# Chebyshev and last products of a graph network: the adjacency as the moving float32r operand, two-part features as weights

### What does this kernel compute?

```python
# layer 2: Chebyshev, K = 4
terms = [x, L @ x]
for _ in range(2, K):
    terms.append(2.0 * (L @ terms[-1]) - terms[-2])
out = jnp.einsum('kni,kio->no', jnp.stack(terms, axis=0), weight)
...
# layer 3
Ax = A @ x
outer = 0.01 * jnp.sum(x * Ax, axis=1, keepdims=True)
out = 1.0 - 0.1 * x - outer
...
x = _layernorm(x + layer(x, adj, ...), axis=-1)   # after each layer
```

### What was edited?

The roles of the operands are swapped in the four passes. The features become the stationary operand, as two parts (`hi` and `lo`, 64 columns each, so 128) of type float32r. The adjacency becomes the moving operand, 512 columns to a matmul: 8 column chunks of 512 make the 4096 outputs, each in one PSUM bank, in two groups of four banks for each pass (the last pass ends in groups of 2, 1 and 1). Since the moving operand then has to be float32r too, the fp8 adjacency is widened to float32r in every pass, 2048 elements at a time, into a ring of five slots: 64 slots a pass, 256 in all, of which ScalarE takes 7 of every 16 and VectorE 9. A bank then holds the sum transposed, with `hi` and `lo` on separate partitions; ScalarE moves it to SBUF (`move_sums`), and TensorE turns it back and adds the parts with a product against a folded identity, after the product of the features with the layer's weights went into the same bank (`join`). VectorE splits the result into `hi` and `lo`. The work ahead of the passes loses `products_u` and the three casts. The normalisations of layer 2 and layer 3 are spread over the slots in chunks of four tiles.

```diff
...
+        SLOTS = 5
+        ring = sb("ring", [P, SLOTS, N // 2], F32R)
+        b_2 = sb("b_2", [P, T, F])
+        rhs = sb("rhs", [P, T, 2, F], F32R)
+        x2_tr = sb("x2_tr", [P, TP * P])
+        moved = sb("moved", [P, 2, 512])
...
+        w2_d = low_part[8][:, 0:K * 2 * F].rearrange("p (k o) -> p k o", k=K)
+        fold = low_part[8][:, K * 2 * F:K * 2 * F + 2 * F].rearrange("p (m f) -> p m f", m=2)
+        scratch = big[:, T * F:2 * T * F].rearrange("p (t f) -> p t f", f=F)
+        prod = low[:, starts[8] - 12 * F:starts[8] - 8 * F].rearrange("p (a f) -> p a f", f=F)
+        square_4 = low[:, starts[8] - 8 * F:starts[8]].rearrange("p (a f) -> p a f", f=F)
...
+        GROUP_BANKS = [(0, 1, 2, 3), (4, 5, 6, 7)] * (K - 1) + [(0, 1, 2, 3), (4, 5), (6,), (7,)]
+        GROUP_PASS = [0, 0, 1, 1, 2, 2, 3, 3, 3, 3]
+        GROUP_AT = [0]
+        for banks in GROUP_BANKS:
+            GROUP_AT.append(GROUP_AT[-1] + T * len(banks) // 4)
+        ALL_SLOTS = GROUP_AT[-1]
+        GROUP_OF = [g for g, banks in enumerate(GROUP_BANKS) for _ in range(T * len(banks) // 4)]
+
+
+        CHUNKS = [(g, q, c) for g, banks in enumerate(GROUP_BANKS) for q, c in enumerate(banks)]
+        JOIN_AT = [GROUP_AT[g + 1] + 4 + 2 * q for g, q, c in CHUNKS]
+        MOVE_AT = [GROUP_AT[g + 1] + SLOTS + 2 * q for g, q, c in CHUNKS]
+        READ_AT = [at + SLOTS + 1 for at in JOIN_AT]
+
+        NORM_AT = [READ_AT[m] + q for m, (g, q, c) in enumerate(CHUNKS) if GROUP_PASS[g] >= K - 2]
+
+        def on_act(n):
+            return n % 16 in (1, 3, 5, 7, 9, 11, 13)
+
+        def slot_rows(n):
+
+            g = GROUP_OF[n]
+            rows = 4 // len(GROUP_BANKS[g])
+            j0 = (n - GROUP_AT[g]) * rows
+            return range(j0, j0 + rows)
+
+        def slot(n):
+            return ring[:, (n + 2) % SLOTS, :].rearrange("p (a c) -> p a c", a=len(slot_rows(n)))
+
+        def slot_source(n):
+            rows, banks = slot_rows(n), GROUP_BANKS[GROUP_OF[n]]
+            return adj8[:, rows[0]:rows[-1] + 1, 512 * banks[0]:512 * (banks[-1] + 1)].bitcast(FP8)
...
+            chain.do(nc.gpsimd.tensor_tensor(fold[:, 1, :], ident[:, 0:F], ident[:, F:2 * F], ALU.add))
+            chain(nc.gpsimd.tensor_scalar(fold[:, 0, :], fold[:, 1, :], 2.0, None, ALU.mult))
+            pool.wait_ge(w2_loaded, 2 * K * 16)
+            chain(nc.gpsimd.tensor_tensor(w2_d[:, 2, :], w2_d[:, 2, :], w2_d[:, 0, :], ALU.subtract))
+            chain.do(nc.gpsimd.tensor_tensor(w2_d[:, 3, :], w2_d[:, 3, :], ident[:, :], ALU.add))
+            pool.sem_inc(folds_ready, 1)
...
+            def convert(n):
+                wait_for_slot(act, n)
+                nc.scalar.activation(slot(n), slot_source(n), ACT.Copy).then_inc(conv_act, 1)
...
+            def move_sums(m):
+
+                g, q, c = CHUNKS[m]
+                act.wait_ge(slot_used, GROUP_AT[g + 1])
+                if m >= 2:
+                    act.wait_ge(joined, m - 1)
+                nc.scalar.activation(moved[:, m % 2, :], bank[c][:, :], ACT.Copy).then_inc(sums_moved, 1)
...
+            for n in range(SLOTS, ALL_SLOTS + 40):
+                for m in range(len(CHUNKS)):
+                    if n == MOVE_AT[m]:
+                        move_sums(m)
+                    i = m - 2 * (T // 4)
+                    if i >= 0 and n == NORM_AT[i] + 3:
+                        square_chunk(i, feat if i < 8 else b_2)
+                    if i >= 0 and n == NORM_AT[i] + 5:
+                        root_chunk(i)
+                if n < ALL_SLOTS and on_act(n):
+                    convert(n)
...
-            def spmm_part(it, n, w, jt0, jt1):
...
-            def products_u(k):
...
+            def use_slot(n):
+
+                g = GROUP_OF[n]
+                p, banks, rows = GROUP_PASS[g], GROUP_BANKS[g], slot_rows(n)
+                if n == GROUP_AT[g] and 1 <= p < K - 1:
+                    pe.wait_ge(lo_ready, GROUPS + (T // 4) * (p - 1) + banks[-1] + 1)
+                if n == GROUP_AT[g] and p == K - 1:
+                    pe.wait_ge(bank_read, banks[-1] + 1)
+                if banks[0] == 0:
+
+                    j = rows[0]
+                    if p == 0 and j % 8 == 0:
+                        pe.wait_ge(lo_ready, j // 8 + 1)
+                    if p >= 1 and j % 4 == 0:
+                        pe.wait_ge(lo_ready, GROUPS + (T // 4) * (p - 1) + j // 4 + 1)
+                if on_act(n):
+                    pe.wait_ge(conv_act, sum(on_act(m) for m in range(n + 1)))
+                else:
+                    pe.wait_ge(conv_dve, sum(not on_act(m) for m in range(n + 1)))
+                for a, j in enumerate(rows):
+                    for b, c in enumerate(banks):
+                        last = nc.tensor.matmul(bank[c][:, :], rhs[:, j, :, :].rearrange("p e f -> p (e f)"),
+                                                slot(n)[:, a, 512 * b:512 * (b + 1)], start=(j == 0), stop=(j == T - 1))
+                last.then_inc(slot_used, 1)
+
+            def join(m):
+
+                g, q, c = CHUNKS[m]
+                p = GROUP_PASS[g]
+                pe.wait_ge(sums_moved, m + 1)
+                for k in range(2):
+                    if p < K - 1:
+                        nc.tensor.matmul(bank[c][:, k * P:(k + 1) * P], x2_tr[:, (2 * c + k) * P:(2 * c + k + 1) * P], w2_d[:, p + 1, :],
+                                         start=True, stop=False, skip_group_check=True)
+                    for a in range(2):
+                        last = nc.tensor.matmul(bank[c][:, k * P + a * F:k * P + (a + 1) * F], moved[:, m % 2, (2 * k + a) * P:(2 * k + a + 1) * P],
+                                                fold[:, 0 if p < K - 2 else 1, :], start=(p == K - 1), stop=True, skip_group_check=True)
+                last.then_inc(joined, 1)
...
+            def convert(n):
+                wait_for_slot(dve, n)
+                v.tensor_copy(slot(n), slot_source(n)).then_inc(conv_dve, 1)
...
+                if b == GROUPS:
+                    convert(0)
+                    convert(2)
+                if 3 <= b:
+                    j = b - 3
+                    dve.wait_ge(hi_ready, j + 1)
+                    v.tensor_tensor(rhs[:, 8 * j:8 * j + 8, 1, :], bank[7 - 2 * (j % 2)][:, :].rearrange("p (t f) -> p t f", f=F),
+                                    rhs[:, 8 * j:8 * j + 8, 0, :].bitcast(F32), ALU.subtract).then_inc(lo_ready, 1)
...
-            def new_pair(p, k, scale, dst):
...
+            def split_sums(m, part):
+
+                g, q, c = CHUNKS[m]
+                hi, lo = rhs[:, 4 * c:4 * c + 4, 0, :], rhs[:, 4 * c:4 * c + 4, 1, :]
+                if part == 0:
+                    dve.wait_ge(joined, m + 1)
+                    if c < 4:
+                        dve.wait_ge(slot_used, GROUP_AT[g + 1] + 4 * c + 4)
+                    chain(v.tensor_copy(hi, sums_of(c)))
+                    if GROUP_PASS[g] == 0:
+                        chain(v.tensor_copy(b_2[:, 4 * c:4 * c + 4, :], sums_of(c)))
+                else:
+                    chain.wait()
+                    v.tensor_tensor(lo, sums_of(c), hi.bitcast(F32), ALU.subtract).then_inc(lo_ready, 1)
+
+            def norm_chunk(i, src, dst, part):
+
+                c = i % 8
+                val, st = src[:, 4 * c:4 * c + 4, :], stat[:, 4 * c:4 * c + 4]
+                if part == 0:
+                    chain.wait()
+                    chain(v.tensor_reduce(st, val, AX_X, ALU.add))
+                if part == 1:
+                    chain.wait()
+                    v.scalar_tensor_tensor(val, bcast(st, F), -1.0 / F, val, ALU.mult, ALU.add).then_inc(centred, 1)
+                if part == 2:
+                    dve.wait_ge(squared, 2 * GROUPS + i + 1)
+                    v.tensor_reduce(st, square_4[:, i % 2 * 4:i % 2 * 4 + 4, :], AX_X, ALU.add).then_inc(var_ready, 1)
+                if part == 3:
+                    dve.wait_ge(std_ready, 2 * GROUPS + i + 1)
+                    chain.do(v.reciprocal(st, root[:, 4 * c:4 * c + 4]))
+                    return v.tensor_tensor(dst[:, 4 * c:4 * c + 4, :], val, bcast(st, F), ALU.mult)
+
+            def x3_chunk(m, part):
+
+                g, q, c = CHUNKS[m]
+                x3, hi, lo = feat[:, 4 * c:4 * c + 4, :], rhs[:, 4 * c:4 * c + 4, 0, :], rhs[:, 4 * c:4 * c + 4, 1, :]
+                if part == 0:
+                    dve.wait_ge(joined, m + 1)
+                    v.tensor_tensor(x3, sums_of(c), b_2[:, 4 * c:4 * c + 4, :], ALU.subtract).then_inc(bank_read, 1)
+                if part == 1:
+                    dve.wait_ge(bank_read, c + 1)
+                if part in (1, 2, 4):
+                    norm_chunk(c, feat, feat, {1: 0, 2: 1, 4: 2}[part])
+                if part == 6:
+                    chain(norm_chunk(c, feat, feat, 3))
+                if part == 7:
+                    chain.wait()
+                    if c < 4:
+                        dve.wait_ge(slot_used, GROUP_AT[g + 1] + 4 * c + 4)
```

(202 more changed lines are left out.)

60 lines of the change are left out of this document (7 added, 53 removed).

### What did one profiled run look like?

The page is one execution under the profiler, slowest core; times in us unless marked ns, Lnnn a source line. Parts: engine busy times, 40 slices in busy tenths (PEclk is TensorE's granted clock), DMA queues, the critical chain, the costliest instruction groups (busy, mean ns, idle before and its releaser), DMA issues.

```text
span 1232.6 us, 45167 instructions
## 1 busy us (share of the span) xinstructions
PE 908.9 (74%) x19644; PEld 878.3 (71%) x19644; DVE 979.2 (79%) x1262; ACT 723.3 (59%) x362; POOL 183.7 (15%) x323
## 2 busy tenths in 40 slices
PE   3777775466666676655667657673899999999998
PEld 3767773366666676655667657673599999999998
DVE  5999986899998999999999999998444354344755
ACT  4777773889998699986999869992500000000000
POOL 0444440330004600037000340000000000000000
PEclk8888887779997778986988868987899999999999
DMA  8999971301001000010010100100000000000000
GB/s 283 392 406 417 405 316 45 131 3 53 20 3 71 2 35 39 3 71 2 8 66 3 71 2 3 41 3 1 1 2 2 2 2 2 2 2 2 10 14 14
DMA packets 21904, 91.01 MB, mean 74 GB/s; under 512 B 11248, under 2 KB 11504, under 8 KB 12528
## 3 DMA queue, kind: packets, MB, share of 16 engines
q1 hardware_dynamic: 20848, 88.35, 18.4%
q10 hardware_dynamic: 896, 0.20, 0.1%
HBM read 86.31 MB, written 2.23 MB: 72 GB/s over the span
## 4 chain that ended last, share of the span: by engine, by line
issue 34%; PE 31%; DVE 16%; POOL 8%; DMA 8%; ACT 1%; ACTq 0%; POOLq 0%; DVEq 0%; SPq 0%
PE bank L695 27%; DMA big<-in_adj_dram 7%; DVE big L908 4%; DVE big L787 4%; DVE mask L917 2%; DVE big L917 2%; POOL r_h L289 1%; DVE mask L908 1%; POOL g_val L277 1%; POOL g_val L279 1%; POOL g_val L274 1%; POOL g_val L273 1%; POOL r_h L293 1%; POOL aux L280 1%; PE bank L651 1%
## 5 line engine op out<-in xcount | busy, mean ns | idle before, releaser
L522 ACT ACTIVATE big<-big,cols 128x4096 fp8e4<-128x4096 f32 x152 | 551.0, 3697 | 58.5 <-PE bank L669 55.7
L669 PE MATMUL bank<-aux,big 128*128 128x54 bf16 x6656 | 233.7, 195 | 220.8 <-DVE big L908 217.8
L669 PEld LDWEIGHTS bank<-aux,big 128*128 128x128 fp8e4 x6656 | 214.6, 102 | 231.3 <-issue 231.3
L695 PEld LDWEIGHTS bank<-big,adj 128*128 128x128 fp8e4 x4096 | 337.9, 98 | 3.0 <-issue 2.9
L695 PE MATMUL bank<-big,adj 128*128 128x192 bf16 x4096 | 338.2, 246 | 2.4 <-issue 2.4
L908 DVE TENSOR_TENSOR big<-big,adj 128x1024 int32<-128x1024 int32 x208 | 271.5, 1327 | 1.3 <-ACT big L522 1.3
L468 ACT ACTIVATE root<-stat,epsc 128x8 f32<-128x8 f32 (+2 forms) x21 | 6.3, 300 | 337.7 <-DVE stat L1055 259.8
L677 PE MATMUL bank<-aux,adj 128*128 128x54 bf16 x4096 | 173.7, 199 | 0.0
L629 PE MATMUL bank<-aux,big 128*128 128x64 bf16 x3072 | 117.2, 208 | 52.9 <-POOL aux L398 52.9
L629 PEld LDWEIGHTS bank<-aux,big 128*128 128x128 fp8e4 x3072 | 114.2, 108 | 56.2 <-issue 56.2
L787 DVE TENSOR_SCALAR_CACHE_REDUCE big<-big 128x2048 uint8<-128x2048 f32 x64 | 145.7, 2278 | 7.8 <-issue 4.8
(11 more groups left out here) (152 smaller groups left out, 548.0 us busy)
## 6 DMA issues: line engine op xcount, KB each, us to landing
big<-in_adj_dram SPq DMA_DIRECT2D x64, 1024.0 KB, 6.9
big<-scratch_rows SPq DMA_DIRECT2D x7, 2048.0 KB, 7.3
big<-scratch_rows SPq DMA_DIRECT2D x4, 512.0 KB, 4.0
feat<-in_x_dram SPq DMA_DIRECT2D x2, 512.0 KB, 5.4
scratch_x<-big SPq DMA_DIRECT2D x4, 256.0 KB, 3.2
big<-scratch_x SPq DMA_DIRECT2D x1, 1024.0 KB, 5.1
out_dram<-feat SPq DMA_DIRECT2D x7, 128.0 KB, 2.0
scratch_rows<-big SPq DMA_DIRECT2D x8, 16.0 KB
```

The lines of the kernel that those rows point to most:

```text
L522: nc.scalar.activation(mask[k % RING].bitcast(FP8), s_row[e], ACT.Sigmoid, bias=k_cur[:, k:k + 1], scale=STEP, saturate=False).then_inc(cm ...
L669: last = nc.tensor.matmul(bank[SUM_BANKS[e][it // PER_BANK]][:, c0:c0 + C3], m8[:, it * P:(it + 1) * P], g[:, jt, e, :, :].rearrange("p q ...
L695: last = nc.tensor.matmul(bank[SP_BANKS[it % ring]][:, 0:3 * F], adj8[:, jt, it * P:(it + 1) * P].bitcast(FP8), parts_of[:, w, jt, :, :].r ...
```

### How long did it take before?

| | |
|---|---|
| time, median of 3 runs | 1235.27 us (1233.35 to 1235.6) |
| profiled execution: its time / its span | 1234.35 / 1232.6 us |
| TensorE busy, share of the span | 908.9 us, 74% |
| VectorE busy | 979.2 us, 79% |
| ScalarE busy | 723.3 us, 59% |
| four adjacency products of layers 2 and 3 | from 886 to 1227 us of the span |
| mean granted TensorE clock | 0.88 of full speed |

### Faster or slower?

New time over old: 0.9531, so faster.

The kernel after the change takes 1177.72 us (median of four, 1174.82 to 1179.73) beside 1235.43 us for the kernel before: the ratio is 0.9531, with a 95% interval from 0.9502 to 0.9561.

What follows compares the result with a forecast made beforehand. TensorE was taken to bound the four products, with ScalarE and VectorE close behind after the change; passes 281 us instead of 341. The sum 1235 - 60 - 6 + 1 gave about 1170 us, between 1130 and 1225.

Steps and rivals of the forecast that it cites:

- A float32r column costs what a bf16 column does: Matmuls of the four passes: 512 columns at 0.43 ns take 220 ns, so 225 us in all, 56 a pass.
- The joins cost 38 us: Small float32 matmuls on TensorE in the passes: some 1.2 us a join, 38 us for 32, in order with the rest.
- the forecast's 141 ns: Price in the joins: a small float32 matmul of 128 columns or fewer takes about 141 ns each of two instructions.
- The widening is the second limit: Passes: ScalarE about 240 us with its other work; VectorE about 176 for 144 slots plus 65 for splits and norms.
- 18 us of stalls: Passes: three engines near 240 to 265 us, in step through five slots, add 18 us, giving 281 instead of 341.
- About 6 us gained ahead of the passes: Ahead of the passes: products and casts leave the chain, for a gain of about 6 us.
- The tail is longer by 1 us: End of the kernel, behind the passes: predicted 1 us longer than before.
- The two ways of ending slower: Rivals for the passes: a dearer float32r column, about 1430 us, or slower VectorE widening, about 1285; chance of slower 0.16.
- float32r was not priced as float32: Rival: float32r columns at float32 cost make 1024 matmuls 498 us, time about 1430 us; no chance of its own given.
- VectorE's widening did not fall to single rate: Rival: VectorE widening copies at 2.28 us make its work 394 us, time about 1285 us; no chance of its own.

### Why was the prediction right, and where it was not?

The forecast was 1170 us between 1130 and 1225, and faster. The measured time is 1178. The main cause of the gain is that TensorE, which bounds the four products, streams two thirds of the columns (1024 x 512 in place of 4096 x 192) at about the same price a column. With the widening cut to almost nothing the matmuls still stood 0.2267 us apart, and with half the columns to a matmul the kernel took 1134.4 us, 43 us less: the columns set the time, not the widening. The matmuls went from 338 us to 232. Of these 106 us the joins take back 39 and the stalls 17; 2 us of gaps of before are gone, and the passes gain 52 (340.7 to 288.2 us). The start of the passes came 8 us earlier, and the end of the kernel takes 6 us longer: 1232.6 to 1178.0 us of span.

Point by point:

- *A float32r column costs what a bf16 column does, 225 us for all.* This was an estimate that no row of before could bear out, and the whole forecast hung on it. It measured 232 us: 0.443 ns a column, against 0.43. The Trainium skill's page "FP8 and Floating Point Precision" (TensorE Precision Notes) says that true float32 takes four passes through the array, and the reduced form reads the 4 bytes and truncates. The runs agree with the four passes: the same matmuls in float32 stood 0.86 us apart, 3.8 times as far, and the kernel took 1813.5 us. That the reduced form truncates, no run here shows.
- *The joins cost 38 us, in order on TensorE.* They cost some 40: 24 of 1.37 us and 8 of 0.92. That the sum came so close is luck. A join is twelve small matmul instructions, eight in the last pass, and at the forecast's 141 ns for one they would be 50 us. The 141 ns were an eighth of the 1.13 us that the trace of before lists for eight such instructions in a row, up to the recorded end of the last one; their starts are 112 ns apart.
- *The widening is the second limit: about 240 us for ScalarE and for VectorE.* With half the columns the passes took 246 us, with ScalarE busy 225 and VectorE 218. A widening copy of 2048 elements took 1.22 us on VectorE, 174 us for its 144 (the forecast has 176, while its price of 2.4 us for 4096 elements gives 173). The Trainium skill's page "VectorE: DVE Perf Modes" (Side-by-side) has 1224 ns for 2048 bf16 elements at two a cycle, and the trace agrees, with an fp8 source and a 4-byte result.
- *18 us of stalls, because three engines of near equal load go in step through five slots.* The size was right (17 us), the reason for much of it was not. VectorE stood still in its own order: the read of a chunk of sums overwrites features that TensorE still needs, and until TensorE has used them VectorE widens nothing, so the ring runs dry. With four such reads moved four to six slots later, and nothing else changed, the passes were 7 us shorter and the kernel took 1167.5 us. The diff had the wait in it (on `slot_used`, ahead of the split); the forecast did not follow it. Of the other 10 us, 1.7 are the first 3.6 us of the passes, in which the granted clock was at half; the forecast had no term for that. The rest was not taken apart further; by the chain of waits most of it lies in the last two passes, behind VectorE's split and norm instructions. With the widening cut to almost nothing, 5 us of the 17 were still there, the half clock among them.
- *About 6 us gained ahead of the passes.* It was 8 in the profiled executions. The layers ahead, which are the same, ended 3 us later in that execution (the division of the attention sums began at 854.6 instead of 851.6 us), so the shorter chain itself gave about 11, nearly twice the term.
- *The tail is longer by 1 us.* This term was the one that missed: it is 6 us longer. The last chunk is now 512 rows at once instead of 256, goes through a move, a join, and the whole norm, and its move stands on ScalarE behind a square that waits for VectorE: the move started 2.6 us after the last matmul ended. With the widening cut to almost nothing it started 0.2 us after, the join took 1.1 us instead of 2.0, at full clock instead of half, and 3.3 of the 6 us were gone.

The two ways of ending slower did not come about: float32r was not priced as float32, and VectorE's widening did not fall to single rate (1.22 us, not 2.28).

### What carries over to other kernels?

Where TensorE is the bound and one operand is exact in few bits, count columns: two float32r parts side by side in the stationary operand made 128 of its columns do the work of three moving bf16 parts, and the columns fell to two thirds; the widening of the other operand, on one engine that had been idle and one that had been half busy, cost 16 us of the 106 saved. A wait that guards an overwrite belongs behind the work that feeds the engine it waits for: in an engine that works in order, four reads placed a few slots too early cost 7 us of the passes. When a stage is rearranged to end in larger pieces, price the last piece through every engine to the output.

### What was not expected of the hardware?

A float32r matmul of 512 columns took 0.2267 us at full granted clock, 13 ns more than 512 columns at 2.4 GHz. The 13 ns are there at 256 columns too (0.120 us, with half the columns to a matmul), so they come with each matmul and not with each column. At half the granted clock they are gone: the same matmuls stood 0.427 us apart, which is 512 columns at 1.2 GHz. What they are is not shown. The Trainium skill's page "TensorE: Matmul & The Clock Gate" (Back-to-back issue gap) gives columns / 2.4 + 2.5 ns for a single matmul at full clock, 216 ns for 512 columns, and about 131 ns for a stream of pairs of weight load and matmul; the measured 226.7 ns lie above both, and the measurement decides. A float32 instruction of 512 columns took 0.43 us, 0.84 ns a column, as did those of 384 columns ahead of the passes (322 ns from start to start). The weight loads of float32r are recorded with 0.19 us, twice those of fp8 (0.098), but matmuls of 256 columns with the same loads stood 0.12 us apart: the record of a load is longer than the time that it takes from the matmuls.
